# Where TensorE's loop over the time steps begins and ends in a recurrent Runge-Kutta kernel

## The edit

TensorE's loop is turned. One stage's list is cut in two: `begin_stage` goes up to the last float32 products, and `end_stage` holds the rest of the high targets. The loop now starts with `end_stage` of stage 0 and ends with `begin_stage` of stage 0 of the next step. The first `begin_stage` stands ahead of the loop, which takes one iteration fewer, and the last step is written out behind it. The order of TensorE's matmuls and of its waits stays; one more register value (`after`) is computed per iteration. The other engines are untouched.

```diff
--- before.py
+++ after.py
@@ -197,29 +197,42 @@
             eng.wait_ge(coupling_loaded, 16 * CH)
             eng.wait_ge(parts_made, PARTS * CH)
             eng.wait_ge(lanes_turned[0][0], 1)
-            with eng.Fori(0, T) as t:
+            def begin_stage(s, step):
+
+                eng.wait_ge(act_ready[0][s], step)
+                for k in range(PER):
+                    to_low(s, k)
+
+                eng.wait_ge(lanes_turned[1][s], step)
+                eng.wait_ge(parts_ready[0][s], step)
+                for k, w in LOW_TO_HIGH[:BEFORE]:
+                    to_high(s, k, w)
+                eng.wait_ge(act_ready[1][s], step)
+                for k in range(PER, CH):
+                    mm = to_low(s, k)
+                mm.then_inc(lanes_ready[0][s], 1)
+
+            def end_stage(s, step):
+                for k, w in LOW_TO_HIGH[BEFORE:]:
+                    to_high(s, k, w)
+                eng.wait_ge(parts_ready[1][s], step)
+                for k in range(PER, CH):
+                    for w in range(PARTS):
+                        mm = to_high(s, k, w)
+                mm.then_inc(lanes_ready[1][s], 1)
+
+
+            begin_stage(0, 1)
+            with eng.Fori(0, T - 1) as t:
                 step = eng.snap(t + 1)
+                after = eng.snap(t + 2)
                 for s in range(STAGES):
-
-                    eng.wait_ge(act_ready[0][s], step)
-                    for k in range(PER):
-                        to_low(s, k)
-
-                    eng.wait_ge(lanes_turned[1][s], step)
-                    eng.wait_ge(parts_ready[0][s], step)
-                    for k, w in LOW_TO_HIGH[:BEFORE]:
-                        to_high(s, k, w)
-                    eng.wait_ge(act_ready[1][s], step)
-                    for k in range(PER, CH):
-                        mm = to_low(s, k)
-                    mm.then_inc(lanes_ready[0][s], 1)
-                    for k, w in LOW_TO_HIGH[BEFORE:]:
-                        to_high(s, k, w)
-                    eng.wait_ge(parts_ready[1][s], step)
-                    for k in range(PER, CH):
-                        for w in range(PARTS):
-                            mm = to_high(s, k, w)
-                    mm.then_inc(lanes_ready[1][s], 1)
+                    end_stage(s, step)
+                    begin_stage((s + 1) % STAGES, after if s == 3 else step)
+            for s in range(STAGES):
+                end_stage(s, T)
+                if s < 3:
+                    begin_stage(s + 1, T)
 
         @block.scalar
         def _(eng):
```

## What the kernel has to compute

```
i_couple = tanh(q) @ coupling.T
dq = q - q ** 3 / 3.0 - p + drive + i_couple + bias
dp = EPSILON * (q + ALPHA - BETA * p)
...
q_next = clip(q + DT / 6.0 * (dq1 + 2 * dq2 + 2 * dq3 + dq4), -CLAMP, CLAMP)
p_next = clip(p + DT / 6.0 * (dp1 + 2 * dp2 + 2 * dp3 + dp4), -CLAMP, CLAMP)
...
out = x + q_trace
```

## Baseline

| | |
|---|---|
| time, median of 3 runs | 6690.58 us (6689.01 to 6690.66) |
| profiled execution's own time | 6689.07 us |
| its span | 6687.3 us |
| granted TensorE clock | 1.00 |
| TensorE matmul (PE) busy | 6639.7 us, 99% |
| TensorE weight load (PEld) busy | 6342.8 us, 95% |
| VectorE (DVE) busy | 5595.2 us, 84% |
| ScalarE (ACT) busy | 1498.7 us, 22% |
| GpSimd (POOL) busy | 1202.6 us, 18% |
| matmuls of the low targets, float32 | 4340.1 us, 131072 of mean 273 ns |
| matmuls of the high targets, bfloat16 | 3500.5 us, 196608 of mean 219 ns |

### One profiled run, no edit

How to read it: one execution, slowest core, us unless ns; L and a number is a source line. 1 busy time by engine, 2 the same in 40 slices (tenths; PEclk the granted TensorE clock), 3 DMA queues, 4 the chain that set the end, 5 groups by cost and what they waited for, 6 DMA issues and landing times.

```text
span 6687.3 us, 725576 instructions
## 1 busy us (share of the span) xinstructions
PE 6639.7 (99%) x327680; PEld 6342.8 (95%) x327680; DVE 5595.2 (84%) x34326; ACT 1498.7 (22%) x10772; POOL 1202.6 (18%) x3588
## 2 busy tenths in 40 slices
PE   8999999999999999999999999999999999999999
PEld 7999999999999999999999999999999999999999
DVE  7888888888888888888888888888888888888888
ACT  2222222222222222222222222222222222222222
POOL 1111111111111111111111111111111111111111
PEclk9999999999999999999999999999999999999999
DMA  0000000000000000000000000000000000000000
GB/s 31 5 5 6 5 5 5 6 5 5 5 5 6 5 5 5 5 6 5 5 5 6 5 5 5 5 6 5 5 5 6 5 5 5 5 6 5 5 5 5
DMA packets 39463, 37.90 MB, mean 6 GB/s; under 512 B 4640, under 2 KB 37408, under 8 KB 39456
## 3 DMA queue, kind: packets, MB, share of 16 engines
q1 hardware_dynamic: 39456, 37.80, 1.8%
HBM read 21.01 MB, written 16.78 MB: 6 GB/s over the span
## 4 chain that ended last, share of the span: by engine, by line
PE 99%; issue 0%; DVE 0%; SPq 0%; DMA 0%; POOLq 0%; POOL 0%
PE lanes L182 58%; PE lanes L191 41%; DMA bias_col<-in_L_cond_bias 0%; DVE parts L335 0%; DVE left L332 0%; SPq L159 0%; SPq L160 0%; SPq L157 0%; POOLq L52 0%; POOL last_force L298 0%; DVE p L399 0%; DVE p L327 0%; DVE turned L369 0%; DVE bias_wide L324 0%
## 5 line engine op out<-in xcount | busy, mean ns | idle before, releaser
L182 PE MATMUL lanes<-whole,act_words 128*8 128x128 f32 x131072 | 4340.1, 273 | 40.9 <-DVE parts L335 27.4
L182 PEld LDWEIGHTS lanes<-whole,act_words 128*8 128x8 f32 x131072 | 3231.3, 89 | 337.1 <-ACT act_words L247 124.4
L191 PE MATMUL lanes<-parts,act_words 128*24 128x128 bf16 x196608 | 3500.5, 219 | 2.7 <-issue 2.7
L191 PEld LDWEIGHTS lanes<-parts,act_words 128*24 128x24 bf16 x196608 | 3202.5, 93 | 3.3 <-issue 3.1
L369 DVE STREAM_TRANSPOSE turned<-lanes 128x128 f32<-128x128 f32 x4096 | 1288.7, 315 | 102.4 <-PE lanes L182 4.1
L341 DVE TENSOR_TENSOR act_words<-act_words 128x32 f32<-128x32 f32 x4097 | 843.8, 206 | 424.6 <-ACT act_words L247 134.9
L247 ACT ACTIVATE act_words<-q_end_low 128x32 f32<-128x32 f32 x2048 | 403.5, 197 | 3220.7 <-DVE q_end_low L387 3220.7
L395 DVE SCALAR_TENSOR_TENSOR m<-p,Q 128x64 f32<-128x64 f32 x2048 | 532.1, 260 | 383.6 <-ACT Q L250 383.6
L247 ACT ACTIVATE act_words<-q_end_high 128x32 f32<-128x32 f32 x2048 | 403.9, 197 | 1884.5 <-DVE q_end_high L387 1884.5
L347 DVE TENSOR_TENSOR act_words<-act_words 128x32 f32<-128x32 f32 x4097 | 749.4, 183 | 0.0
L375 DVE TENSOR_REDUCE current<-turned 128x32 f32<-128x96 f32 x2048 | 538.1, 263 | 0.0
(11 more groups left out here) (36 smaller groups left out, 2824.1 us busy)
## 6 DMA issues: line engine op xcount, KB each, us to landing
x_in<-in_x SPq DMA_DIRECT2D x128, 128.0 KB, 2.1
out<-x_out SPq DMA_DIRECT2D x128, 128.0 KB, 1.7
whole<-in_L_cond_coupling SPq DMA_DIRECT2D x8, 256.0 KB, 5.8
rows<-in_L_cond_coupling SPq DMA_DIRECT2D x8, 256.0 KB, 5.8
Q<-in_cond SPq DMA_DIRECT2D x1, 32.0 KB, 1.7
bias_col<-in_L_cond_bias SPq DMA_DIRECT2D x1, 4.0 KB, 6.5
```

Of the source, the lines that this page charges most:

```text
L182: mm = eng.matmul(lanes[0][j * LANES:j * LANES + B, 0:PER * LANES], act_words[s % 2][:, k, 0, :], whole[:, k, j, :, :].rearrange("p c i -> ...
L191: mm = eng.matmul(lanes[1][j * LANES:j * LANES + PARTS * B, 0:PER * LANES], held, parts[w][:, k, j, :, :].rearrange("p c i -> p (c i)"), s ...
```

## A guess before measuring

The prediction took VectorE's list, not TensorE's late start, to set the end of stage 0. With 0 to 0.01 us per step removed and about 0 added, it forecast 6688 us, range 6653 to 6712.

## Timing with the edit

Run time stayed within half a per cent, up by 0.15%.

| | before | changed |
|---|---|---|
| median of 22 runs | 6690.72 us (6689.01 to 6694.73) | 6701.39 us (6698.75 to 6702.51) |
| ratio | | 1.0015, 95% interval 1.0008 to 1.0021 |
| span of the profiled execution | 6687.3 us | 6699.7 us |
| granted TensorE clock | 1.00 | 1.00 |
| matmul busy | 6639.7 us | 6661.2 us |

The change costs 10.7 us. The spans of the two traces differ by 12.4 us, which divide so (starts of TensorE's runs of products in the traces): the first product starts 0.8 us earlier, the first 20 steps take 1.65 us more, the 480 steps after them 7.9 us more (16.4 ns each), the last 12 steps 3.8 us more, and what follows the last product 0.1 us less. So one part recurs in every step, and another falls at the end. Of the first 20 steps' 1.65 us the recurring part makes 0.3 us; the rest falls in the first pass through the code, and the earlier first product offsets much of it.

The account below looks back on a forecast made before the run.

Parts of the forecast that it names:

- the old stall: TensorE's loop turn at the step's end, before stage 0: about 0.08 us per step, 41 us in all, predicted off the path.
- VectorE's slack: At the end of stage 0, VectorE takes the low products' transpose 0.13 us after TensorE's last matmul, so VectorE sets the end.
- about 0 added: The sum's cost term for the loop turn at its new place behind the float32 products: about 0 us per step.
- the float32 products' backlog: At the turn's new place, the queue of slow float32 matmuls should cover most of the loop turn.
- a little slack: Uncovered delay reaches only stage 0's high products, which have some slack before the next stage's second half; no size given.
- a turn that isn't covered: Slower case, at the turn's new place: some 0.04 us per step added, 6711 us; chance of slower 0.28.
- the case that the old stall was on the path: Faster case, at stage 0's start: half or more of 0.08 us per step comes back, 6655 us; chance of faster 0.24.

## Looking back

### Why the prediction was half right

The change moved the point where TensorE's loop over the steps turns back: from the start of a stage to behind the stage's last float32 products. The forecast was 6688 us, the measured time 6701.4 us beside 6690.7 us. A stage's products wait for two tanh of the stage before, that of the low group of targets and then that of the high group; they are called low tanh and high tanh here.

**Main cause.** The time got longer by 10.7 us for two things that come with the move and not from the place itself. First, the loop's new head lies, by the pauses of the first pass, about one weight load and matmul ahead of the end of a 256-instruction block of code, and behind the turn the second load comes up to 0.18 us after the first; that delays the high products of stage 0, their tanh, and the second low products of stage 1, by 16 ns a step on average in the traces. Second, the last step is written out behind the loop, as code that runs once, and TensorE waits 1.32 and 1.75 us for it. With the head moved 64 instructions into a block the kernel took 6697.1 us; with the written-out step left out, 6695.4 us; with both, 6690.0 us. The kernel before took 6690.8 us beside the first of these and 6692.6 us beside the other two.

**Right: the old stall was not on the path.** The prediction said that TensorE's late start at stage 0 costs nothing, since the second low products wait for the high tanh and VectorE's list sets the transpose behind them. The changed kernel starts stage 0 73 ns earlier (52 ns behind the low tanh, not 125), and from low tanh to low tanh the stage takes 3310 ns, before 3308. The second products gained only 22 ns before they met the high tanh, and those were lost at VectorE's transpose. With the head moved off the edge a step takes as long as before, 12.987 us in both traces.

**Right in kind, wrong in margin: VectorE's slack.** The prediction took from one step's rows that VectorE takes the low group's products 0.13 us after TensorE has made them, and called that slack. At stage 1, where VectorE waits for TensorE, 67 ns pass there too, so about half of it was none. And that step was of the kind that comes every fourth time, in which VectorE runs some 56 ns late (13.03 us, the others 12.97). In the other three TensorE and VectorE arrived together. The conclusion held all the same, in part by luck: what was removed was covered by VectorE's list in all steps, but by this reading more delay at the old place would have cost time in most of them.

**Wrong, and the step that failed: "about 0 added".** The prediction held that the float32 products' backlog would cover the turn at its new place and that what is left has a little slack. The backlog does cover the turn: with the head moved, the loads behind it come at their usual pace in every step. It doesn't cover the turn and the late loads behind the head together. The slack was there, some 35 to 46 ns, but in two of four steps the high products of stage 0 end 67 ns late, and stage 1 takes about 26 ns more. That is 0.016 us per step on average. The prediction also gave 0.04 us per step, and 6711 us, as the price of a turn that isn't covered. The measured time lies between that and the forecast, but for another reason, since the turn is covered once the loop's address is changed.

**Not counted: the written-out step.** The prediction doesn't name the step that is written out behind the loop, so it stands at nothing in its "about 0 added", without a reason. The last 12 steps took 3.8 us longer in the changed kernel's trace, and taking the written-out step out gave back 6.0 us with the head at the edge and 7.1 us with the head moved (7.8 and 8.9 us against the kernel before beside each). Written out in the kernel before, with nothing else changed, it took 4.0 us more (ratio 1.0005, interval 0.9996 to 1.0014).

**A slip in the sum.** For the case that the old stall was on the path and half of it or more comes back, the prediction gave 6655 us. Half of 0.08 us in 512 steps is 20 us, which makes 6670 us; 6655 us takes nearly all of it.

**Open.** Why the late load shows in three of four steps only, by 0.13 or 0.18 us after the first load, and in the fourth hardly at all, no run tells: the turn itself lies at the same time in all. That it comes from the end of a block is inferred from the place of the head, which was moved to one other address only. Also, the shares of the two causes aren't settled: the traces give the late loads 8.4 us and the written-out step 3.8 us, the runs 4 to 5 us and 4 to 9 us. The kernel with the head moved loses 6.3 us by its runs and 3.4 us by its trace, whose execution was the fastest of eleven, and why the others were slower wasn't found.

### What to carry to other kernels

Before a stall is removed, look at what the work behind it waits for next: here 73 ns vanished in a tanh 22 ns later and in VectorE's list behind that. A loop that is turned or peeled also gets a new address and new code: look in the first pass for the pauses that mark blocks of code, try the loop's head away from their ends, and let a last iteration run through the loop where its surplus work is harmless. Read a margin from several steps, since one step in a timeline may be of a rare kind.

### What the runs showed of the hardware

With the loop's head about one load and matmul ahead of an edge between two blocks of code, the loads behind the taken branch came 0.13 to 0.18 us late in three of four steps, in steady state, long after all the code had been read (9 packets of instructions in the whole run); with the head 64 instructions into a block they weren't late. Code that ran for the first time made TensorE wait up to 1.75 us per 256 instructions.

The loop's turn on TensorE, changed kernel, sequencer's instructions of the line of the loop (times in ns, minimum, median, maximum):

```profile
L226 PEldq MOVE  x512: 35/37/38, 29.3 to 6668.2; - x171
L226 PEldq ALU_OP  x511: 32/32/32, 48.7 to 6680.8; - x171
L226 PEldq COMPARE_BRANCH  x511: 76/208/232, 48.8 to 6680.9; - x171
```

A branch that is taken took 208 ns in the median, and the last one, which isn't, 76 ns. The Trainium skill, "Advanced Engine Details and Errata", section "Control Flow Timing", gives a compare-and-branch about 108 ns; here the measurement decides.
